# A convolution block with two branches on one core: the stores of each turn are issued after that turn's copies have landed

**Profile.** The page is one execution under the profiler, slowest core; times in us unless marked ns, Lnnn a source line. Parts: engine busy times, 40 slices in busy tenths (PEclk is TensorE's granted clock), DMA queues, the critical chain, the costliest instruction groups (busy, mean ns, idle before and its releaser), DMA issues.

```text
span 181.1 us, 5835 instructions
## 1 busy us (share of the span) xinstructions
PE 138.3 (76%) x2396; PEld 75.2 (42%) x2396; DVE 141.9 (78%) x277; ACT 109.2 (60%) x224; POOL 93.1 (51%) x139
## 2 busy tenths in 40 slices
PE   0020178919999999999999779869999999997340
PEld 0020132303333556565466364534675466743330
DVE  0079898868726959679989978997999999999830
ACT  2478391999975671944955652752855586545620
POOL 8900363605023586135233859631799935587460
PEclk9999999996999999999999999999999999999955
DMA  4999999999589999999998989898579999686956
GB/s 151 409 410 409 411 409 408 412 410 397 146 265 246 290 255 271 247 290 271 281 283 267 292 288 293 301 297 274 171 259 351 374 371 383 213 310 227 356 211 232
DMA packets 29418, 54.97 MB, mean 303 GB/s; under 512 B 2384, under 2 KB 19536, under 8 KB 27856
## 3 DMA queue, kind: packets, MB, share of 16 engines
q1 hardware_dynamic: 28976, 54.14, 89.4%
q10 hardware_dynamic: 416, 0.46, 0.7%
HBM read 32.80 MB, written 21.79 MB: 301 GB/s over the span
## 4 chain that ended last, share of the span: by engine, by line
PE 37%; DVE 18%; issue 10%; ACT 2%; POOL 1%; DVEq 0%
PE pf L902 17%; PE pt L886 11%; DVE reg L710 5%; DVE reg L700 5%; DVE xs L715 4%; PE pt L841 3%; DVE bs L724 2%; PE px L927 1%; PE pf L841 1%; PE pt L852 1%; ACT junks L481 1%; POOL cw L402 1%; PE pf L936 1%; ACT junks L478 0%; DVE xs L192 0%
## 5 line engine op out<-in xcount | busy, mean ns | idle before, releaser
L902 PE MATMUL pf<-reg,cst 128*128 128x512 f32 x128 | 59.4, 606 | 2.4 <-issue 1.3
L481 ACT ACTIVATE junks<-xs,sm 128x1024 bf16<-128x1024 f32 x31 | 35.5, 1148 | 21.9 <-DVE xs L715 21.7
L715 DVE SCALAR_TENSOR_TENSOR xs<-pf,cst,xs 128x1024 f32<-128x1024 f32 x31 | 38.4, 1265 | 2.8 <-PE pf L902 2.7
L902 PEld LDWEIGHTS pf<-reg,cst 128*128 128x128 f32 x128 | 22.9, 189 | 30.0 <-issue 29.7
L423 ACT ACTIVATE wa<-xs 128x1024 bf16<-128x1024 f32 x28 | 29.3, 1066 | 9.2 <-DMA xs<-x_dram 9.2
L334 POOL TENSOR_TENSOR pre<-cst,sv 128x512 f32<-128x512 f32 x15 | 15.9, 1062 | 19.7 <-ACT reg L458 10.5
L192 POOL TENSOR_TENSOR xs<-xs,sm 128x128 f32<-128x128 f32 x58 | 21.4, 403 | 8.3 <-ACT sm L465 8.3
L700 DVE STREAM_TRANSPOSE reg<-pt 128x1024 f32<-128x1024 f32 x16 | 19.9, 1243 | 6.2 <-PE pt L886 5.9
L560 DVE BATCH_NORM_STATS2 sm<-xs 128x6 f32<-128x512 f32 x36 | 22.5, 682 | 0.3
L724 DVE TENSOR_REDUCE bs<-xs 128x9 f32<-128x576 f32 x32 | 22.5, 746 | 0.0
L303 POOL TENSOR_TENSOR sm<-sm 128x8 f32<-128x8 f32 x4 | 6.6, 1639 | 27.8 <-DVE sm L587 27.8
(11 more groups left out here) (110 smaller groups left out, 143.7 us busy)
## 6 DMA issues: line engine op xcount, KB each, us to landing
xs<-x_dram SPq DMA_DIRECT2D x15, 1024.0 KB, 18.9
fc<-fd SPq DMA_DIRECT2D x48, 306.0 KB, 4.7
out_dram<-xs SPq DMA_DIRECT2D x32, 256.0 KB, 4.7
out_dram<-xs SPq DMA_DIRECT2D x16, 512.0 KB, 3.6
fd<-own SPq DMA_DIRECT2D x20, 153.0 KB, 5.5
fd<-reg SPq DMA_DIRECT2D x12, 153.0 KB, 6.9
xs<-x_dram SPq DMA_DIRECT2D x2, 512.0 KB, 17.3
cst<-columns_dram ACTq DMA_DIRECT2D x1, 319.0 KB, 5.1
```

What stands on the lines that cost most here:

```text
L481: act.activation(junk[m % 2], plane(n, c), ACT.Square, bias=nwb[:, c:c + 1], accum_out=accq[:, 1, m:m + 1]).then_inc(s_sq, 1)
L715: dve.scalar_tensor_tensor(out=plane(n, c), in0=pf[c][:, :], scalar=fb[:, c:c + 1], in1=plane(n, c), op0=ALU.add, op1=ALU.add, accum_out=r ...
L902: mm = pe.matmul(pf[c][:, h * HALF:(h + 1) * HALF], fw[:, 128 * c:128 * (c + 1)], y2[n % 2][:, h * HALF:(h + 1) * HALF], start=True, stop= ...
```

**Starting point.**

| | us |
|---|---|
| median of 3 runs | 183.85 |
| lowest and highest | 182.86, 184.98 |
| the profiled execution, its own time | 183.04 |
| span of the profile | 181.1 |
| PE busy | 138.3 (76%) |
| DVE busy | 141.9 (78%) |
| ACT busy | 109.2 (60%) |
| POOL busy | 93.1 (51%) |

**Reference program.**

```python
x = x + _L0_conv_ref(_gn(x), ...)
x = x + _L1_conv_ref(_gn(x), ...)

# _L0_conv_ref, x is normalised
f = relu(einsum('nchw,oc->nohw', x, cw) + conv_b)             # 256 -> 64 channels
g = relu(einsum('nc,oc->no', x.mean((2, 3)), cw) + conv_b)    # per image
# taps of each image and channel from g, wk and the mean over the images
gk  = relu(a0 * K_img  + a1 * K_dom  + b)     # 5x5 taps
gk2 = relu(a2 * K2_img + a3 * K2_dom + b2)    # 3x3 taps, dilation 2
y1 = depthwise_conv(f, gk, pad 2) + adap_bias
y2 = depthwise_conv(f, gk2, pad 2, dilation 2) + atrous_bias
out = einsum('nchw,oc->nohw', concat(y1, y2), fuse_w) + fuse_b

# _L1_conv_ref: windowed attention; in the blocks of the padded border the mask
# (mpatch > 0) excludes the real pixels
sim = where(mask, -finfo.max, q k^T + rel_pos)
out = softmax(sim) v @ Wout_w.T + Wout_b
```

**Modification.** One wait is added in turns 2 to 13, after the copies (and, where there are any, the writes of f) are issued and ahead of the stores of the border rows. Each copy adds 16 to its buffer's semaphore when it has landed, so the value 48 * (n // 2 + 2) is reached when all three copies of image n + 2 are there. The inner rows' store stands behind it in the same program, and so waits as well.

```diff
                     first = {0: 6, 1: 8, 2: 10, 3: 12, 5: 14}[n]
                     write_f(first)
                     write_f(first + 1)
+                if 2 <= n < N - 2:
+                    sp.wait_ge(s_cp[n % 2], 48 * (n // 2 + 2))
                 if n >= 2:
                     outer(n - 2)
                 if 6 <= n < 14:
```

**Outcome.** Run time went up by 6.4%.

| | before | after |
|---|---|---|
| median | 184.41 us (182.86 to 185.28, 4 runs) | 195.52 us (194.84 to 197.26, 4 runs) |
| ratio to before | | 1.064 (95% interval 1.058 to 1.070) |
| span of the profiled execution | 181.1 us | 192.9 us |
| PE busy, DVE busy | 138.3, 141.9 us | 142.9, 142.7 us |
| moved | 54.97 MB, 303 GB/s | 54.97 MB, 285 GB/s |

The change costs 11.1 us. Medians are taken over all executions of a kernel, ratios over its fast ones alone, since single executions took over 1.5% more than the fastest of the same kernel. The engines do nearly the same work in a longer span.

What follows compares the result with a forecast made beforehand. SyncE's serial queue was taken to bound the kernel: eight cycles of 7.6 us from turn 5's copies at 96.5 reach 157.3, landing at 163.4 instead of last taps at 157.06; about 6.3 us later, 190.0 us, range 185.8 to 195.0.

Steps and rivals of the forecast that it cites:

- The direction, and its mechanism: SyncE's queue, turns 2 to 13: standing still until copies land makes it serial and the kernel slower by over 1%, chance 0.86.
- a slack of some 4 us: Between issue and TensorE's use of an image's copies: some 4 us, used up by the time turn 13's copies land.
- the length of the cycle: SyncE's queue: 1.2 us to third copy's issue, 4.9 landing, 1.7 for three stores; 7.8, taken as 7.6 against 6.0 before.
- a floor from bytes: One queue cycle: 0.94 MB copies and 1.05 MB stores at 374 GB/s, 5.3 us, plus about 2 us without flow: 7.3.
- The start of the cycles: Early turns lose some 2 us, as the queue also writes f; turn 5's copies go at 96.5 instead of 94.53.
- The way to the other side: Copies land in 3.2 us, cycle 6.1, slack covers it: 183.5 or 181 us; within 1% 0.09, faster by over 1% 0.05.
- Idle DMA engines: In each queue cycle, about 2 us in which nothing flows between the copies' landing and the next store.

**Why the prediction was wrong: the direction held, the cycle was sized too short.**

- **Main cause.** The added wait makes the queue that issues nearly all DMAs serial: issue three copies, wait for their landing, issue three stores, and only then issue the next copies. The cycle lasts 8.3 us in the trace (copies of turn 5 at 97.59, of turn 13 at 163.96). Before, these eight turns of the queue took 6.6 us each, and TensorE went from image to image in about 6 us at the end. After them TensorE's last taps begin at 169.47 us instead of 157.06; the kernel takes 195.5 instead of 184.4 us. With the same wait placed behind the stores it took 183.8 us beside 185.1 us of the kernel before, so neither the wait nor the time spent in it (14.2 us there) is the cost, but the stores, and the next copies after them, that stand behind it.
- **The direction, and its mechanism, were right.** The prediction said that a slack of some 4 us between a copy's issue and its use would be used up and that TensorE would then start when copies land. In the trace after, the taps of the last images all begin with a wait for the copies, of 0.5 to 2.3 us. The copies of turn 13 go 16.9 us later than before and the last taps begin 12.4 us later, so 4.5 us went into the slack. With the wait in the first six of its twelve turns the kernel lost 1.7%, in the last six 3.4%. That fits slack that has to be eaten first, but the intervals (0.3 to 3.1% and 2.7 to 4.0%) leave room for an equal price in every turn.
- **The step that failed: the length of the cycle, forecast as 7.6 us.** Its terms were 1.2 us to the third copy's issue, 4.9 us landing, 1.7 us for the stores, 7.8 in all, which the prediction then lowered toward a floor from bytes of 7.3. Measured in turns 6 to 12: 1.8 to 2.2 us (2.1 on average), 4.2 to 5.3 us (4.6), and 1.5 us for three stores. The first term was mis-sized: behind stores just issued, the issue of one of the first two copies took 1.2 to 1.6 us instead of 0.6. The trace of the kernel before already showed such a price: three copies took 3.05 us to issue at 141.48, when the DMA engines were full, against 1.73 at 109.33. And the lowering had no ground: a floor is not an estimate. Eight cycles at 0.7 us more are 5.6 of the 6.1 us by which the last taps came later than forecast.
- **The start of the cycles** (copies of turn 5) was forecast 2 us late (96.5); it was 3.1 us late (97.59). The third copy of turn 4 took 5.9 us to land; that the writes of f issued in turn 3 slowed it is likely, but was not tested. That is another 1.1 us; the last landing took 5.5 us after the first issue where 6.1 were forecast, and gives 0.6 back. 5.6 + 1.1 - 0.6 is 6.1.
- **The last cycle** took 9.5 us: the issue of its third store took 2.12 us instead of 0.5. This 1.6 us is part of the 5.6 above, and the prediction had no term for it. It was no wait for GpSimd, which had finished the inner rows of that image at 144.6 us, 17 us earlier. With the stores' bytes cut to a quarter the issue of the same store took 2.2 us, so its own bytes are not the reason either; the cause stays open.
- **The way to the other side did not come.** It assumed that copies land in 3.2 us once no stores stand behind them, for a cycle of 6.1 us. The landing stayed at 4.5 us in the median. The next copies go out 1.5 us after the stores' first issue, right behind their bytes, but these bytes are a small part of it: with the stores cut to a quarter of their bytes and the wait kept, the landing was 3.9 us in the median and 4.1 to 4.3 for the third copy, the cycle 6.9 us at its shortest and 7.5 on average, and the kernel took 193.3 us beside 186.1 of the kernel before. Even then the cycle is above a turn.
- **Idle DMA engines** were in the forecast's floor as about 2 us in each cycle. The trace has it: in the cycle of 130 to 138 us no bytes from 136 to 137 us, and little on either side (147 and 103 GB/s), though the queue was released at 136.76. The Trainium skill, page "DMA: Bandwidth & Descriptors", section "Anatomy of one DMA — SWDGE (gpsimd) path", says that the semaphore's update waits for the receipt of the last byte and that "any semaphore wait happens on the issuing sequencer before dispatch". That section is on DMAs that GpSimd issues. For SyncE's queue in this kernel the trace agrees: bytes fell away within 135 to 136 us, and the stores were issued only from 136.78.
- **That delayed stores harm by themselves** is not borne out. With the copies issued by ScalarE the kernel took 191.5 us with the wait ahead of the stores and 193.6 us without it, though with the wait SyncE stood 68.1 us for the landing. Both are slower than the kernel before (185.1 us), so a small cost of late stores could be hidden; TensorE waited for copies in both, and why the move costs that much was not taken apart.

**What to carry to other kernels.**

A wait in a queue that issues DMAs is priced by what stands behind it, not by how long it lasts: the same wait for the same landing cost 11 us ahead of three stores and nothing behind them. Add up the queue's cycle (issue, landing, what is issued after it) and compare it with the turn of the busiest engine; here an excess of 1.7 us in each of eight turns, and 3.1 us lost before them, made the copies 16.9 us late; the slack of the buffers took 4.5 of it, and the rest moved the last taps. Take the terms from rows that show the queue under the load that the change will create, and do not shave the sum toward a bound.

**What the runs showed of the hardware.**

- The issue of one DMA of 306 KB mostly took 0.45 to 0.6 us. In the changed kernel it took 1.2 to 1.6 us, as an entry of its own in the chain, for the second copy behind three stores just issued, in each of turns 7 to 12. With the stores' bytes cut to a quarter the second copy took 0.59 us in turns 6 to 9, but the third took 1.19 and 1.54 us in turns 7 and 8, and one copy 1.7 us in each of turns 10 and 11. In both kernels the issue of the third store of turn 12 took 2.1 to 2.2 us. What sets it stays open.
- In the changed kernel TensorE's granted clock fell to its lower level (1.2 GHz, a granted share of 0.50 from 138 to 139 us) at about 137 us, right after TensorE had stood 1.59 us for copies, and the 128 matmuls of those taps took 3.52 us instead of 2.03. The same followed a stop of 2.71 us that ended at 120.20 (3.50 us). It did not follow every such stop: after 2.17 us that ended at 169.47 the taps took 2.03 us. The lower clock was not on the chain, since the copies did not wait for TensorE any more.
